# Column quarters, a Gram matrix for the first variance, and GpSimd's work divided with VectorE, in a one-layer tower

**Profile.** The page is one execution under the profiler, slowest core; times in us unless marked ns, Lnnn a source line. Parts: engine busy times, 40 slices in busy tenths (PEclk is TensorE's granted clock), DMA queues, the critical chain, the costliest instruction groups (busy, mean ns, idle before and its releaser), DMA issues.

```text
span 130.1 us, 2070 instructions; the slowest of 8 cores (128.1 to 130.1 us)
## 1 busy us (share of the span) xinstructions
PE 109.0 (84%) x641; PEld 68.6 (53%) x641; DVE 75.3 (58%) x167; ACT 72.5 (56%) x217; POOL 82.8 (64%) x88
## 2 busy tenths in 40 slices
PE   0059999999889865999779996789999999799990
PEld 0047657463444322544444444454689888678860
DVE  2041254826679896677987997731553366694302
ACT  0130134693869919769678984822095578765400
POOL 2510030249679997756999999977999999305000
PEclk9999999999999998559999999999999999999999
DMA  3354999999999999999999506560601700000202
GB/s 25 84 134 131 226 272 331 341 295 320 280 302 307 292 328 317 320 315 292 248 307 353 203 27 158 131 200 0 161 0 26 215 5 0 0 0 3 81 0 81
DMA packets 14486, 23.13 MB, mean 178 GB/s; under 512 B 1440, under 2 KB 6560, under 8 KB 14476
## 3 DMA queue, kind: packets, MB, share of 16 engines
q1 hardware_dynamic: 9004, 14.25, 37.1%
q0 software_dynamic: 4704, 8.73, 24.8%
q10 hardware_dynamic: 768, 0.03, 0.3%
HBM read 22.48 MB, written 0.52 MB: 177 GB/s over the span
## 4 chain that ended last, share of the span: by engine, by line
PE 64%; DVE 12%; POOL 7%; ACT 6%; issue 4%; DMA 4%; SPq 1%; ACTq 0%; DVEq 0%; POOLq 0%
PE scores L701 8%; PE bank L741 6%; PE bank L677 5%; ACT probs L404 5%; PE scores L757 4%; PE scores L758 4%; DMA emb_w<-tok_b 4%; PE bank L773 4%; PE bank L774 4%; PE bank L758 3%; PE bank L757 3%; PE scores L657 3%; POOL w_lo L337 3%; PE bank L709 3%; PE scores L677 3%
## 5 line engine op out<-in xcount | busy, mean ns | idle before, releaser
L404 ACT ACTIVATE probs<-scores,neg_max 128x256 f32<-128x256 f32 x64 | 29.5, 481 | 8.7 <-DVE neg_max L512 7.7
L337 POOL TENSOR_TENSOR w_lo<-w,w_hi 128x512 fp32r<-128x512 f32 (+1 forms) x24 | 28.3, 1200 | 0.0
L512 DVE TENSOR_REDUCE neg_max<-scores 128x4 f32<-128x1024 f32 x16 | 19.3, 1219 | 7.7 <-PE scores L701 7.7
L701 PE MATMUL scores<-k_split,q_all 64*128 64x512 f32 x64 | 19.1, 677 | 4.9 <-ACT probs L404 4.6
L523 DVE SCALAR_TENSOR_TENSOR probs<-probs,ratio 128x256 f32<-128x256 f32 x32 | 19.0, 634 | 0.4
L331 POOL TENSOR_TENSOR ratio<-sums,minus_one 128x2 f32<-128x2 f32 x16 | 12.2, 762 | 9.6 <-ACT probs L404 9.4
L404 ACT ACTIVATION_READ_ACCUMULATOR probs<-scores,neg_max 128x1 f32 x64 | 13.7, 214 | 0.0
L409 ACT ACTIVATE d_t<-bank 128x512 f32<-128x512 f32 x16 | 9.6, 602 | 4.7 <-PE bank L709 4.7
L709 PEld LDWEIGHTS bank<-ident,probs 128*128 128x128 f32 x64 | 8.0, 156 | 8.1 <-issue 4.5
L709 PE MATMUL bank<-ident,probs 128*128 128x128 f32 x64 | 11.5, 302 | 0.9 <-ACT d_t L409 0.7
L757 PE MATMUL scores<-w_lo,q_t 128*128 128x512 f32 (+1 forms) x28 | 11.1, 398 | 0.0
(11 more groups left out here) (144 smaller groups left out, 209.8 us busy)
## 6 DMA issues: line engine op xcount, KB each, us to landing
w<-w_t SPq DMA_DIRECT2D x4, 1024.0 KB, 21.4
w_hi<-w_t POOLq DMA_DIRECT2D x4, 1024.0 KB, 18.0
weights<-w_t SPq DMA_DIRECT2D x3, 768.0 KB, 25.6
w<-w_t SPq DMA_DIRECT2D x2, 768.0 KB, 30.4
w_hi<-w_t POOLq DMA_DIRECT2D x2, 768.0 KB, 34.7
w_hi_a<-w_t POOLq DMA_DIRECT2D x2, 768.0 KB, 6.0
weights<-wq_t SPq DMA_DIRECT2D x2, 512.0 KB, 6.7
weights<-wk_t SPq DMA_DIRECT2D x2, 512.0 KB, 6.7
```

Source lines behind the costliest of these rows:

```text
L337: pool.tensor_tensor(low, raw, high.bitcast(F32), ALU.subtract).then_inc(lo_ok, 1)
L404: activation(probs[:, n % SLOTS, a, :], b[0][:, a * T:(a + 1) * T], ACT.Exp, bias=neg_max[:, n, a:a + 1], accum_out=sums[:, n, a:a + 1]).t ...
L512: vec.tensor_reduce(neg_max[:, 2 * n:2 * n + 2, :].rearrange("p u a -> p (u a)"), scores[n % 2][:, :].rearrange("p (a t) -> p a t", a=4), ...
L701: last = matmul(b[s][:, :], q_all[rows, c, y, i * P:(i + 1) * P], k_split[rows, c, :, :].rearrange("p a t -> p (a t)"), start=True, stop=True)
```

**Starting point.**

| what | value |
|---|---|
| time, median of 3 runs | 132.45 us (132.33 to 133.17) |
| profiled execution, slowest core | span 130.1 us |
| spans of the 8 cores | 128.1 to 130.1 us |
| mean granted TensorE clock of the dies | 0.973 and 0.974 |
| busy on the slowest core | TensorE 109.0, VectorE 75.3, ScalarE 72.5, GpSimd 82.8 us |
| chain that ended last | TensorE 64%, VectorE 12%, GpSimd 7%, ScalarE 6% |
| moved by DMA | 23.13 MB, mean 178 GB/s, near 300 GB/s up to about 73 us |

**Computes.**

```python
h = (emb[x] @ W + b) * sqrt(512)
n = layernorm(h)
q, k, v = n @ Wq.T, n @ Wk.T, n @ Wv.T            # 16 heads, two half heads of 16 each
attn = softmax(q1 k1 / 4) @ v - lam * softmax(q2 k2 / 4) @ v
attn = rmsnorm(attn) * subln * (1 - LAMBDA_INIT)
h = h + attn @ Wo.T
xq = quant8(layernorm(h))                         # round(x * 127 / amax)
x1, x3 = split(xq @ w13.T)                        # hidden 1408
inner = rmsnorm(relu(x1)**2 * x3) * norm_w
out = h + quant8(inner) @ w2.T
```

**Patch.**

- wk and wq are loaded in three pieces each (128, 128 and 256 columns) with wk first, and the first piece of both is asked for ahead of the gather; GW works by piece.
- The variance of the first layer norm is no longer taken from the embedded rows: a Gram matrix of the centred weights (GR), its product with the gathered rows (YV) and a product and a sum on VectorE give it. Its reciprocal root is spread by a matmul (RV) and multiplied into the turned rows. The embedding product EM moves behind most of the attention.
- 34 warm-up matmuls stand ahead of the first transpose (ET) where 20 stood behind it. The small filling matmuls between jobs are gone.
- RS is gone: VectorE takes the reciprocal. VectorE also takes all k splits, the eviction of DT 8, 10 of the 24 LO jobs, 5 of the 11 LO2 jobs, and more of G3, the centring of the second tile and one scaling.
- The high parts no longer wait for the last piece of wv.
- M0, LI, I0 and IA are parts of the old MS, L2 and I1 jobs which can now stand earlier. All four engines have new orders, and many PSUM banks are other ones.

```diff
-WARM_UPS = 20
+WARM_UPS = 34
+COLS = [(0, P), (P, P), (2 * P, 2 * P)]
+COLS_OF = [COLS, COLS, [(0, D // 2), (D // 2, D // 2)]]
...
-PE_ORDER = [('ET', 0), ('WU', 0), ('VT', 0), ('GW', (0, 0, 0)), ('EM', 0), ('GW', (0, 0, 1)), ('EM', 1), ('GW', (1, 0, 0)), ('GW', (1, 0, 1)),
-('GW', (0, 1, 0)), ('VS', 0), ('GW', (0, 1, 1)), ('QK', 0), ('QK', 1), ('S', 0), ('S', 1),
...
+PE_ORDER = [('WU', 0), ('ET', 0), ('VT', 0), ('GR', 0), ('GW', (1, 0)), ('YV', 0), ('GW', (0, 0)), ('RV', 0), ('GW', (1, 1)), ('QK', 0),
+('GW', (0, 1)), ('S', 0), ('QK', 1), ('S', 1),
...
-POOL_ORDER = [('LN', 0), ('LN', 1), ('HI', 0), ('RS', 0), ('HI', 1), ('HI', 2), ('RS', 1), ('HI', 3), ('HI', 4), ('HI', 5), ('RS', 2),
-('QE', 2), ('QE', 3), ('RS', 3), ('LO', (0, 0)), ('LO', (0, 1)), ('LO', (0, 2)), ('RS', 4), ('RS', 5), ('LO', (0, 3)),
...
+POOL_ORDER = [('HI', 0), ('LN', 0), ('HI', 1), ('HI', 2), ('LO', (0, 0)), ('HI', 3), ('LO', (0, 1)), ('GO', 14), ('LO', (0, 2)),
+('MS', 0), ('HI', 4), ('LO', (0, 3)), ('HI', 5), ('LO', (1, 3)), ('MS', 1), ('GO', 24), ('LO', (2, 0)), ('MS', 2), ('HI2', 0),
...
-FILL = {('AV', 0): 2, ('DT', 2): 2, ('SQ', 1): 1, ('U3', (1, 2, 0)): 1, ('DT', 3): 1, ('S', 9): 1, ('U3', (0, 0, 0)): 1, ('SQ', 3): 4,
-('S', 11): 1, ('AV', 4): 2, ('DT', 4): 1, ('SQ', 0): 1, ('S', 10): 1}
+FILL = {}
...
-            load_half(0, wq_t, 0)
+            load_piece(1, wk_t, 0)
+            load_piece(0, wq_t, 0)
             for i in range(TT):
                 sp.wait_ge(gathered[i], 16)
-            load_half(1, wk_t, 0)
-            load_half(0, wq_t, 1)
-            load_half(1, wk_t, 1)
...
+            for piece in (1, 2):
+                load_piece(1, wk_t, piece)
+                load_piece(0, wq_t, piece)
...
                 if kind == "LN":
-                    rsqrt(rstd[:, n:n + 1], var_eps[:, n:n + 1], 1, var_ok, n + 1, rstd_ok)
+                    rsqrt(rstd[:, :], var_eps[:, :], TT, var_ok, 1, rstd_ok)
+                elif kind == "GO":
+                    pool.wait_ge(mixed_ok, n)
...
-                elif kind == "RS":
-                    pool.wait_ge(exp_ok, 4 * (n + 1))
-                    us = slice(2 * n, 2 * n + 2)
-                    pool.tensor_tensor(ratio[:, us], sums[:, us, 1], minus_one[:, :], ALU.pow).then_inc(rs_ok, 1)
...
                 elif kind == "HI":
-                    pool.wait_ge(w_in[2][1], 16)
                     pool.dma_start(w13_piece(w13_hi, n), w13_piece(w13_t.rearrange("(k p) f -> p k f", p=P), n)).then_inc(hi_in[n], 16)
...
                 elif kind == "LN":
-                    dve.wait_ge(emb_done, n + 1)
-                    step(vec.bn_stats(stats[:, n, :], bank[FIXED_BANKS["EM", n]][:, :]))
-                    step(vec.bn_aggr(mv[:, n, :], stats[:, n, :]))
-                    vec.tensor_scalar(var_eps[:, n:n + 1], mv[:, n, 1:2], float(D), EPS, ALU.mult, ALU.add).then_inc(var_ok, 1)
+                    dve.wait_ge(quad_done, 1)
+                    dve.wait_ge(floor_ok, 1)
+                    step(vec.tensor_tensor(squares[:, :, 0:E1], b[0][:, 0:TT * E1].rearrange("p (i e) -> p i e", i=TT), vecs[:, :, :], ALU.mult))
+                    vec.tensor_reduce(var_eps[:, :], squares[:, :, :], AX.X, ALU.add).then_inc(var_ok, 1)
...
                 elif kind == "RT":
-                    dve.wait_ge(rs_ok, n + 1)
+                    dve.wait_ge(exp_ok, 4 * (n + 1))
                     us = slice(2 * n, 2 * n + 2)
+                    step(vec.reciprocal(ratio[:, us], sums[:, us, 1]))
...
+                elif kind == "GR":
+                    pe.wait_ge(emb_ct_ok, 1)
+                    for k in range(KD):
+                        last = matmul(b[0][0:E1, 0:E1], emb_ct[:, k, :], emb_ct[:, k, :], start=(k == 0), stop=(k == KD - 1))
+                    last.then_inc(gram_done, 1)
+                elif kind == "YV":
+                    pe.wait_ge(vec_t_ok, 1)
+                    pe.wait_ge(gram_ok, 1)
+                    for i in range(TT):
+                        last = matmul(b[0][:, i * E1:(i + 1) * E1], vec_t[:, i, :], gram[:, :], start=True, stop=True)
+                    last.then_inc(quad_done, 1)
...
-                elif kind == "VS":
+                elif kind == "RV":
+                    pe.wait_ge(rstd_ok, 1)
                     for i in range(TT):
-                        pe.wait_ge(vs_ok, i + 1)
-                        last = transpose(b[0][0:E1, i * P:(i + 1) * P], vs[:, i, :], ident[:, :])
-                    last.then_inc(vs_turned, 1)
+                        last = matmul(b[0][0:E1, i * P:(i + 1) * P], rstd[:, i:i + 1].to_broadcast([P, E1]), ident[:, :], start=True, stop=True)
+                    last.then_inc(rstd_spread, 1)
```

More of the change, by code:

```diff
@@ L42 @@
 NORMS = [(0, 0, 2), (0, 2, 2), (1, 0, 2), (1, 2, 1), (1, 3, 1)]
-AV_BANKS = [5, 6, 5, 6, 5]
-DVE_RESTS = ()
-DVE_NORM_W = ((1, 1), (1, 2))
+AV_BANKS = [5, 6, 6, 2, 4]
+DVE_CENTRES = (1,)
+DVE_SCALES = ((1, 0),)
+BY_ACT = [(i, part) for i in range(TT) for part in range(len(PARTS)) if (i, part) not in DVE_SCALES]
 W2_PIECES = [(0, 3), (3, 6), (6, 8), (8, KF)]
@@ L50 @@
 RSTD, AMAX, SCALE, INV, RMS, AMAX2, SCALE2, INV2, VAR, MS, MINUS = range(11)
[L53 to L91, removed]
[3 rows of a table removed]
-    return jobs
@@ L98 @@
[L98 to L102, removed]
@@ L114 @@
-G_ORDER = [n[0:2] for kind, n in PE_ORDER if kind == "GW" and n[2] == 1]
-FILL = {('AV', 0): 2, ('DT', 2): 2, ('SQ', 1): 1, ('U3', (1, 2, 0)): 1, ('DT', 3): 1, ('S', 9): 1, ('U3', (0, 0, 0)): 1, ('SQ', 3): 4, ('S', 11): 1, ('AV', 4): 2, ('DT', 4): 1, ('SQ', 0): 1, ('S', 10): 1}
-FIXED_BANKS = {
-    ("WU", 0): 0, ("ET", 0): 4, ("VT", 0): 6, ("EM", 0): 7, ("EM", 1): 5, ("VS", 0): 6, ("V", 0): 5, ("V", 1): 6,
-    ("GW", (0, 0)): 0, ("GW", (1, 0)): 1, ("GW", (0, 1)): 7, ("GW", (1, 1)): 5, ("GW", (2, 0)): 7, ("GW", (2, 1)): 6,
-    ("NORM", 0): 7, ("NORM", 1): 7, ("NORM", 2): 0, ("NORM", 3): 0, ("NORM", 4): 2,
[4 rows of a table removed]
-}
@@ L130, in norm_of, with by_dve @@
+G_ORDER = [n for kind, n in PE_ORDER if kind == "GW"]
+BY_DVE = set(DVE_ORDER)
+def by_dve(jobs):
+    return sum(1 for job in jobs if job in BY_DVE)
+FILL = {}
+FIXED_BANKS = {
[5 rows of a table added]
+}
+QK_BANKS = [(7, 6), (5, 7), (4, 5), (7, 5)]
+BANK_OF_STAGE = {"GE": "GW", "VE": "V", "HE": "EM", "LN": "YV", "VS": "RV", "SQ": "NORM", "MS": "NORM", "RB": "NORM", "AT": "NORM", "G1": "U1", "G2": "U3"}
 def norm_of(n):
@@ L142, in banks_of @@
     if kind in ("QK", "QE"):
-        return [(2, 3), (4, 6), (6, 7), (6, 7)][n]
+        return QK_BANKS[n]
     if kind == "DT":
@@ L229, in build @@
         idx_in, gathered, emb_w_in = sem("idx_in"), [sem("gathered0"), sem("gathered1")], sem("emb_w_in")
-        w_in = [[sem(f"w_in{m}{half}") for half in range(2)] for m in range(3)]
+        w_in = [[sem(f"w_in{m}{piece}") for piece in range(len(COLS_OF[m]))] for m in range(3)]
         wo_in = sem("wo_in")
@@ L272, in _, with load_piece @@
             sp.dma_start(emb_w[E:E1, :], tok_b).then_inc(emb_w_in, 16)
-            def load_half(m, src, half):
-                cols = slice(half * HALF, (half + 1) * HALF)
-                sp.dma_start(wqkv[:, m, :, cols], src.rearrange("(k p) e -> p k e", p=P)[:, :, cols]).then_inc(w_in[m][half], 16)
-            load_half(0, wq_t, 0)
+            def load_piece(m, src, piece):
+                c0, w = COLS_OF[m][piece]
+                sp.dma_start(wqkv[:, m, :, c0:c0 + w], src.rearrange("(k p) e -> p k e", p=P)[:, :, c0:c0 + w]).then_inc(w_in[m][piece], 16)
+            load_piece(1, wk_t, 0)
+            load_piece(0, wq_t, 0)
             for i in range(TT):
                 sp.wait_ge(gathered[i], 16)
-            load_half(1, wk_t, 0)
-            load_half(0, wq_t, 1)
-            load_half(1, wk_t, 1)
-            for half in range(2):
-                load_half(2, wv_t, half)
+            for piece in (1, 2):
+                load_piece(1, wk_t, piece)
+                load_piece(0, wq_t, piece)
+            for piece in range(2):
+                load_piece(2, wv_t, piece)
             sp.dma_start(wo[:, :, :], wo_t.rearrange("(k p) e -> p k e", p=P)).then_inc(wo_in, 16)
@@ L322, in _ @@
                     rsqrt(rms[:, i, heads], ms[:, i, heads], chunks * HC, ms_ok, n + 1, rms_ok)
-                elif kind == "QE" and n >= 2:
-                    pool.wait_ge(masks_ok, 3)
-                    pool.wait_ge(k_all_ok, n - 1)
-                    for a in range(2):
-                        pool.tensor_scalar(k_split[:, n, a, :], k_all[:, :], half_mask[:, a:a + 1], None, ALU.mult).then_inc(k_split_ok, 1)
-                elif kind == "RS":
-                    pool.wait_ge(exp_ok, 4 * (n + 1))
-                    us = slice(2 * n, 2 * n + 2)
-                    pool.tensor_tensor(ratio[:, us], sums[:, us, 1], minus_one[:, :], ALU.pow).then_inc(rs_ok, 1)
                 elif kind == "LO":
@@ L480, in _ @@
                 elif kind == "LN":
-                    dve.wait_ge(emb_done, n + 1)
```

(113 more changed lines are left out.)

81 lines of the change are left out of this document (45 added, 36 removed), and 12 rows, old and new, of tables (FIXED_BANKS, mixed).

**Outcome.** New time over old: 0.990, so faster.

| what | before | after |
|---|---|---|
| first times | 132.45 us (median of 3) | 130.62 us (the profiled execution) |
| median of 20 runs each | 132.57 us | 132.58 us |
| lowest and highest of the 20 | 131.99 and 135.09 us | 130.18 and 136.40 us |
| ratio to the kernel before | 1 | 0.990 (0.987 to 0.993) |
| spans of the 8 cores | 128.1 to 130.1 us | 122.5 to 128.8 us |

Every ratio here is taken from runs in which neither die (cores 0 to 3, cores 4 to 7) showed a disturbed clock, while a median in microseconds holds all runs. By the ratio the kernel became about 1% faster, some 131.2 us (0.990 x 132.57), where 124.5 us had been forecast. Over all 20 runs the medians are equal, and the changed kernel scatters more.

The account below looks back on a forecast made before the run. The way to the first scores and the attention, where TensorE is busiest but stalls, were taken as the bounds. 132.45 - 5.5 (start) - 2.5 (attention stretch), nothing for the feed-forward, gave 124.5 us, range 121.0 to 128.0 us.

Parts of the forecast that it names:

- The first scores at about 17 us, a gain of 5.5 us: Start to first scores: moved warm-ups, embedding products off the way and smaller folds bring them from 22.49 to about 17 us.
- strongest way to a slower kernel: Early high parts share full queues with wq, wk, wv; missing fillers lower the clock; near 134 us; slower by over 1%: 0.06.
- 2.5 us of gain: First scores to first feed-forward product, 64.2 us before: less TensorE idling was to save 2.5 us.
- I count nothing there: From the first feed-forward product at 86.67 us on: nearly all products the change keeps, so no gain or loss counted.
- relief for GpSimd: Between first scores and feed-forward: the ratio and 10 of 24 low parts of 1.2 us leave GpSimd, within the 2.5 us.

**Why the prediction was wrong.**

The forecast was 124.5 us; the kernel came out at 0.990 of the kernel before, about 131 us. The direction was right, and the size was 8 us forecast and some 1.3 us measured. Two things that the forecast left out of its sum took the difference: a late piece of wk, which had to share the DMA queues with the early high parts and held up the first scores, and VectorE instructions that were held by GpSimd's unbroken runs of low parts behind the attention. They are shown by undoing them: with the high parts of w13 held back until wv had landed, the changed kernel took 127.4 us, with GpSimd's two runs of low parts held until VectorE was past its own work there, it took 127.6 us, and with both edits it took 122.65 us (0.925 of the kernel before, 0.920 to 0.931).

- **"The first scores at about 17 us, a gain of 5.5 us" failed.** They came at 18.1 to 19.6 us on four cores and at 22.7 to 23.4 us on the four others, where the kernel before had 19.7 to 22.4 us, and the slowest core is the time. The forecast listed the work that stays on TensorE and counted no wait for its data. But the second piece of wk is folded ahead of the first q and k, and it is asked for only behind the gather, when the first megabyte of high parts has been asked for. On a late core it took 8.7 us to land, and TensorE waited 4.4 us. With the high parts held back it landed in 4.0 us and the first scores stood at 15.9 to 17.8 us on all cores. So the work itself was counted right, and the wait for wk is the term that was missing.
- **The clock doubled that loss.** On the late cores TensorE stood idle ahead of the late piece, and the granted clock was 0.50 to 0.65 from 16 to 24 us, near the lower of the two levels; the steps from that fold to the first scores took 5.3 us instead of 2.7. With filling matmuls in the gap the clock stayed at 1.00. On core 6, where the piece was as late in both kernels, the first scores came at 20.22 us instead of 22.70. The Trainium skill, in "TensorE: Matmul & The Clock Gate", Part 1, names two states of the clock, 1.2 GHz when cold and 2.4 GHz when warm. These rows agree: a fold took 1.96 us at the low clock and 1.04 to 1.07 us at the high one.
- **The loss was named as a rival and kept out of the sum.** The forecast gave early high parts that hold up wq, wk and wv, with a falling clock, as its strongest way to a slower kernel, near 134 us, and kept it out of its range. The late pieces were real, and holding the high parts back gave 3.8 us (131.2 less 127.4). They did not make the kernel slower than before, since the attention gave back as much. The clock fell elsewhere than that rival said: the attention without its fillers ran at 1.00 from 32 to 60 us on the slowest core (0.88 before), and the falls stand ahead of the first scores and behind the attention. The Trainium skill, in "DMA: Bandwidth & Descriptors", section "Queues, rings and completion order", says that a DMA engine goes round the queues that have work, a packet at a time. By that rule a queue with megabytes waiting takes its turns from a queue with one small urgent piece. The trace agrees that the two shared the time: from 6 to 18 us on core 4 the high parts' queue moved 1.13 MB and the weights' queue 1.09 MB. It does not show the turns: they were 592 packets against 1873.
- **"2.5 us of gain" between the first scores and the feed-forward was right in size, in part by luck.** On core 1 it was 63.2 us before and 60.9 us after, but as the difference of two things. The attention itself gained 3.7 us. How much of that is the ratio and the low parts that left GpSimd, as forecast, and how much the granted clock, which from 32 to 60 us rose from 0.94 to 1.00 on this core, is not shown. The stretch behind the attention, in which the forecast saw no loss, lost 1.4 us, from 13.9 to 15.3 us; with GpSimd's runs held back it took 10.6 us. VectorE's ratio of 128x2, 0.22 us by itself, took 4.09 us beside a run of three low parts on GpSimd. TensorE waited 1.8 us for the mix that hangs on it, and 1.2 us for the layer norm that stands behind it on VectorE.
- **"I count nothing there" for the feed-forward failed by 1.3 us.** From the first feed-forward product to the end it was 43.7 us before and 44.9 us after on core 1. The low parts that moved to VectorE were forecast as relief for GpSimd, and not as work that both engines do at the same time. One of them took 4.67 us beside a run of four on GpSimd, where the next of its size took 0.55 us, and TensorE waited 2.2 us for that next one. It waited 1.7 us more for the layer norm of the second tile, where before the change it waited 0.7 us in all from the first feed-forward to the first down product. No run wins this loss back: with the waits on GpSimd the low part took 1.04 us, but that stretch grew by another 0.9 us on three cores and by about 2.4 us on five.
- On VectorE and GpSimd the Trainium skill, in "SBUF — State Buffer", section "Who interferes with whom", says that a VectorE instruction with two inputs in SBUF contends with a GpSimd instruction that reads SBUF, and that the order of issue decides which of the two is blocked. The traces agree on the kind: the three long instructions, of 4.09, 4.67 and 3.48 us, all had two SBUF inputs, while a reduction of scores beside GpSimd's low parts in the kernel before kept its 1.2 us. On the order they are less clear: the ratio's record starts 0.6 us ahead of GpSimd's first low part, and still it was VectorE that waited. They go further than one instruction: VectorE was held through the whole run of three. Why it was let in between others is open: in the kernel before, a run of three took 3.73 us and a ratio inside it 0.36 us, and with the waits on GpSimd a ratio inside its run of three took 0.38 us.
- The filling matmuls ahead of the late piece bought next to no time by themselves (0.988 of the kernel before, the changed kernel 0.990), although they mended the start. TensorE's idle times behind the attention were followed by a clock of 0.57 there on the slowest core. With the high parts and GpSimd's runs both held back, all cores have a mean clock of 0.984 or more.

Not tried: longer rows in wk's and wq's pieces, and which of the three early high parts does the most harm. With the high parts held only until the second piece of wq had landed, the kernel took 0.960 (0.955 to 0.966) of the kernel before, much as with the hold until wv had landed.

**What to carry to other kernels.**

When a change brings bulk transfers forward, look at what small transfer is asked for behind them, and which engine has it next in its order: 256 KB behind an early megabyte took 8.7 us instead of 4.0 here, and one wait on the bulk gave about 3.8 us back. When work is divided between VectorE and GpSimd, keep GpSimd's unbroken runs of instructions that read SBUF off the moments at which VectorE has a short two-input instruction on the path, and look again afterwards, since the next one may be caught instead. Price an idle TensorE at more than the idle time: here a wait that made a core 2.8 us late was followed by 2.6 us more at the low clock, and the slowest core sets the time.
